# Layer 0's units multiply x1 by the upper half of the last layer's W1

### Which function is being tuned?

```python
x = _layernorm(x + _L0_gnn_ref(x, edge_attr_128, edge_index, ...), axis=-1)   # x1
x = _layernorm(x + _L1_gnn_ref(x, edge_index, ...), axis=-1)

def _L1_gnn_ref(node_feat, edge_index, W1, b1, W2, b2):
    src, dst = (edge_index[0], edge_index[1])
    msgs = node_feat[src]
    agg = jax.ops.segment_sum(msgs, dst, num_segments=n)
    deg = jax.ops.segment_sum(jnp.ones_like(dst, ...), dst, num_segments=n)
    agg = agg / jnp.maximum(deg, 1.0)[:, None]
    h = jnp.concatenate([node_feat, agg], axis=-1)
    h = jax.nn.relu(h @ W1 + b1)          # W1 is 256x128: upper half for node_feat, lower for agg
    h = jax.nn.relu(h @ W2 + b2)
    return h
```

### What does the change do?

For each unit of layer 0, once x1 is turned into xT1_u, one more sub-step (step 9) multiplies it by the upper half of W1 into ps_u, and ScalarE copies the product over xT1_u. That is stored in x1T_d, one step later than before (10 instead of 9). The load of xT_u moves from step -4 to -3. In a last unit TensorE makes only the product with the lower half; VectorE adds the loaded part to it, in a new sub-step k=1, into the loaded buffer, and ScalarE's ReLU reads that buffer instead of PSUM.

```diff
--- before.py
+++ after.py
@@ -110,7 +110,7 @@
 
 
 VISITS_AT = {s: [i for i, v in enumerate(VISITS) if v[0] == s] for s, d, lo, hi in VISITS}
-UNIT_AT = {s0 + k: (u, k) for u, (lo, hi, s0) in enumerate(UNITS) for k in range(-4, U_LEN + 1)}
+UNIT_AT = {s0 + k: (u, k) for u, (lo, hi, s0) in enumerate(UNITS) for k in range(-3, U_LEN + 2)}
 LAST_VISIT = [max(i for i, (s, d, b0, b1) in enumerate(VISITS) if 112 * d - SLACK < P * hi) for lo, hi in LAST_UNITS]
 L_STEPS = (0, 2, 3, 5, 8, 9, 10)
 
@@ -657,6 +657,7 @@
     u_xT_in, u_hidden, u_silu, u_out, u_scaled, u_skip, u_sum, u_sd, u_rs, u_x1, u_hi, u_lo, u_tr, u_xT = (
         sem(f"un_{n}") for n in ("xT_in", "hidden", "silu", "out", "scaled", "skip", "sum", "sd", "rs", "x1", "hi", "lo",
                                  "tr", "xT"))
+    u_pre, u_half, l_sum = sem("un_pre"), sem("un_half"), sem("l_sum")
     u_dv, x1_out, x1T_out = sem("un_parts"), sem("x1_out"), sem("x1T_out")
 
     either = iter((l1_mm, u_xT_in, u_hidden, u_silu, u_out, u_scaled, u_skip, u_sum, u_sd, u_rs, u_x1, u_hi, u_lo, u_tr, u_xT,
@@ -787,7 +788,7 @@
 
         def unit_loads(s):
 
-            u = unit_at(s, -4)
+            u = unit_at(s, -3)
             if u is not None:
                 cols, n = columns(u)
                 if u > 0:
@@ -798,10 +799,10 @@
                 cols, n = columns(u)
                 sp.wait_ge(u_x1, u + 1)
                 sp.dma_start(v["x1_d"][cols, :].rearrange("(j p) n -> p j n", p=P), x_u[:, 0:n, :]).then_inc(x1_out, 16)
-            u = unit_at(s, 9)
+            u = unit_at(s, 10)
             if u is not None:
                 cols, n = columns(u)
-                sp.wait_ge(u_xT, u + 1)
+                sp.wait_ge(u_half, u + 1)
                 sp.dma_start(v["x1T_d"][:, cols], xT1_u[:, 0:n * P]).then_inc(x1T_out, 16)
 
         def unit_degrees(s):
@@ -880,7 +881,7 @@
             pool.wait_ge(x1_out, 16 * (u + 1))
             pool.wait_ge(x1T_out, 16 * (u + 1))
             if w >= RL:
-                pool.wait_ge(l_hidden, w - RL + 1)
+                pool.wait_ge(l_relu, w - RL + 1)
                 pool.wait_ge(l_z, w - RL + 1)
             pool.dma_start(xT_l[r][:, 0:n * P], v["x1T_d"][:, cols]).then_inc(l_xT_in[r], 16)
             pool.dma_start(x_l[r].rearrange("p (j n) -> p j n", n=D)[:, 0:n, :],
@@ -1111,6 +1112,11 @@
                 dve.wait_ge(changed, CHANGE["visit", LAST_VISIT[w]])
                 dve.wait_ge(dg_io, 64 * (1 + next(u for u, (b0, b1, s0) in enumerate(UNITS) if LAST_UNITS[w][1] <= b1)))
                 V.tensor_tensor(sumT[:, cols], sumT[:, cols], deg[:, cols], ALU.mult).then_inc(l_mean, 1)
+            if k == 1:
+                n, half = last_columns(w)[1], xT_l[w % RL]
+                dve.wait_ge(l_hidden, w + 1)
+                dve.wait_ge(l_xT_in[w % RL], 16 * (w // RL + 1))
+                V.tensor_tensor(half[:, 0:n * P], ps_h[w % 2][:, 0:n * P], half[:, 0:n * P], ALU.add).then_inc(l_sum, 1)
             if k == 3:
                 n, x = last_columns(w)[1], w % 2
                 z = z_l[w % RZ].rearrange("p (j n) -> p j n", n=D)[:, 0:n, :]
@@ -1267,7 +1273,7 @@
                 pe.wait_ge(changed, CHANGE["sums", s // GQ - 1])
                 pe.wait_ge(u_xT_in, 16 * (u + 1))
                 if u > 0:
-                    pe.wait_ge(u_xT, u)
+                    pe.wait_ge(u_half, u)
                 T.matmul(o, wagg[:], sumT[:, cols], start=True, stop=False)
                 T.matmul(o, bagg[:], deg[0:1, cols], start=False, stop=False)
                 T.matmul(o, u1a[:], xT_u[:, 0:n * P], start=False, stop=True).then_inc(u_hidden, 1)
@@ -1300,6 +1306,13 @@
                 for j in range(n):
                     last = T.matmul(ps_u[:, j * D:(j + 1) * D], x_u[:, j, :], ident[:], is_transpose=True, start=True, stop=True)
                 last.then_inc(u_tr, 1)
+            u = unit_at(s, 9)
+            if u is not None:
+                cols, n = columns(u)
+                if u == 0:
+                    pe.wait_ge(v["l1_in"], 64)
+                pe.wait_ge(u_xT, u + 1)
+                T.matmul(ps_u[:, 0:n * P], w1[:, 0, :], xT1_u[:, 0:n * P], start=True, stop=True).then_inc(u_pre, 1)
 
         def last_step(w, k):
 
@@ -1312,11 +1325,9 @@
                     pe.wait_ge(pre_add, NQ)
                     pe.wait_ge(cnt_copy, NQ)
                 if w >= 2:
-                    pe.wait_ge(l_relu, w - 1)
-                pe.wait_ge(l_xT_in[w % RL], 16 * (w // RL + 1))
-                T.matmul(o, w1[:, 0, :], xT_l[w % RL][:, 0:n * P], start=True, stop=False)
+                    pe.wait_ge(l_sum, w - 1)
                 pe.wait_ge(l_mean, w + 1)
-                T.matmul(o, w1[:, 1, :], sumT[:, cols], start=False, stop=True).then_inc(l_hidden, 1)
+                T.matmul(o, w1[:, 1, :], sumT[:, cols], start=True, stop=True).then_inc(l_hidden, 1)
             if k == 2:
                 n, x = last_columns(w)[1], w % 2
                 pe.wait_ge(l_relu, w + 1)
@@ -1455,17 +1466,20 @@
                 if u > 0:
                     act.wait_ge(x1T_out, 16 * u)
                 A.activation(xT1_u[:, 0:n * P], ps_u[:, 0:n * P], ACT.Copy).then_inc(u_xT, 1)
+            u = unit_at(s, 9)
+            if u is not None:
+                n = columns(u)[1]
+                act.wait_ge(u_pre, u + 1)
+                A.activation(xT1_u[:, 0:n * P], ps_u[:, 0:n * P], ACT.Copy).then_inc(u_half, 1)
 
         def last_step(w, k):
 
             if k == 1:
                 n, x = last_columns(w)[1], w % 2
-                act.wait_ge(l_hidden, w + 1)
-                if w == 0:
-                    act.wait_ge(silu, NQ)
+                act.wait_ge(l_sum, w + 1)
                 if w >= 2:
                     act.wait_ge(l_y, w - 1)
-                A.activation(hT_l[x][:, 0:n * P], ps_h[x][:, 0:n * P], ACT.Relu, bias=b1_sb[:, 0:1]).then_inc(l_relu, 1)
+                A.activation(hT_l[x][:, 0:n * P], xT_l[w % RL][:, 0:n * P], ACT.Relu, bias=b1_sb[:, 0:1]).then_inc(l_relu, 1)
             if k == 4:
                 n, x = last_columns(w)[1], w % 2
                 act.wait_ge(l_var, w + 1)
```

### What does the profiler show before the change?

The page is one execution under the profiler, slowest core; times in us unless marked ns, Lnnn a source line. Parts: engine busy times, 40 slices in busy tenths (PEclk is TensorE's granted clock), DMA queues, the critical chain, the costliest instruction groups (busy, mean ns, idle before and its releaser), DMA issues.

```text
span 2129.6 us, 58406 instructions
## 1 busy us (share of the span) xinstructions
PE 1909.5 (90%) x19559; PEld 1710.2 (80%) x19559; DVE 1674.9 (79%) x5684; ACT 1459.4 (69%) x3771; POOL 1513.4 (71%) x1620
## 2 busy tenths in 40 slices
PE   5798988988898998898998999999989999999895
PEld 5687777877787887788887888988979889889773
DVE  7598887877787787787887888888877888887555
ACT  4577776776586676676776677777777677767414
POOL 7677777777777777777777777777777777777310
PEclk8899997998898999999999999999999999999998
DMA  8577776676677686778787788888889888988882
GB/s 276 153 213 216 196 230 192 187 226 186 202 218 227 188 237 192 240 223 249 210 266 220 215 255 256 231 275 232 260 219 286 263 252 238 278 270 277 272 270 65
DMA packets 305362, 487.73 MB, mean 229 GB/s; under 512 B 121343, under 2 KB 183945, under 8 KB 305057
## 3 DMA queue, kind: packets, MB, share of 16 engines
q10 hardware_dynamic: 94161, 245.05, 35.5%
q1 hardware_dynamic: 158895, 129.93, 21.1%
q0 software_dynamic: 52000, 108.96, 19.6%
HBM read 375.62 MB, written 108.13 MB: 227 GB/s over the span
## 4 chain that ended last, share of the span: by engine, by line
POOL 48%; issue 18%; PE 16%; DVE 8%; DMA 6%; ACT 2%; ACTq 1%; DVEq 1%; SPq 0%; POOLq 0%
POOL gath L899 48%; DMA gath<-P_d,src_i 4%; PE ps_l L1257 4%; PE ps_pre L1200 3%; PE ps_cnt L1221 3%; DVE edgeK L961 2%; PE ps_sum L1241 2%; DVE pre L974 1%; DVE edgeL L959 1%; ACT counts L1363 1%; DMA A_v<-A_d 1%; PE ps_pre L1207 1%; DVE sumT L1007 1%; PE ps_pq L442 0%; PE ps_pre L1319 0%
## 5 line engine op out<-in xcount | busy, mean ns | idle before, releaser
L899 POOL DMA_INDIRECT gath<-P_d,src_i x1527 | 1447.6, 948 | 473.0 <-issue 451.4
L961 DVE TENSOR_SCALAR edgeK<-iotaK,key 128x500 bf16<-128x500 f16 (+1 forms) x1564 | 666.9, 486 | 0.0
L1200 PE MATMUL ps_pre<-wc,eT_c 128*128 128x128 f32 x3128 | 613.6, 318 | 1.9 <-issue 1.9
L1221 PE MATMUL ps_cnt<-edgeK,edgeL 128*128 128x250 bf16 (+1 forms) x3128 | 482.1, 302 | 90.3 <-ACT counts L1363 49.7
L1200 PEld LDWEIGHTS ps_pre<-wc,eT_c 128*128 128x128 f32 x3128 | 508.7, 204 | 24.0 <-issue 2.0
L1363 ACT ACTIVATE counts<-ps_cnt 128x1000 bf16<-128x1000 f32 x391 | 404.4, 1034 | 174.6 <-issue 90.6
L1241 PE MATMUL ps_sum<-edgeN,h 128*128 128x40 f32 x3128 | 420.3, 285 | 46.8 <-ACT h L1419 46.7
L1241 PEld LDWEIGHTS ps_sum<-edgeN,h 128*128 128x128 f32 x3128 | 389.8, 196 | 70.5 <-ACT h L1419 58.2
L974 DVE TENSOR_TENSOR pre<-ps_pre,gath 128x512 f32<-128x512 f32 x384 | 260.9, 680 | 234.1 <-DMA gath<-P_d,src_i 169.0
L1221 PEld LDWEIGHTS ps_cnt<-edgeK,edgeL 128*128 128x128 bf16 x3128 | 289.5, 101 | 160.8 <-DVE edgeK L961 72.6
L1419 ACT ACTIVATE h<-pre 128x512 f32<-128x512 f32 x391 | 243.7, 623 | 231.3 <-DVE pre L974 219.6
(11 more groups left out here) (184 smaller groups left out, 1369.8 us busy)
## 6 DMA issues: line engine op xcount, KB each, us to landing
eT_c<-eT ACTq DMA_DIRECT2D x193, 512.0 KB
A_d<-counts ACTq DMA_DIRECT2D x168, 384.0 KB
rel_c<-rel_d ACTq DMA_DIRECT2D x193, 240.0 KB
A_v<-A_d SPq DMA_DIRECT2D x68, 448.0 KB
A_v<-A_d SPq DMA_DIRECT2D x97, 256.0 KB
gath<-P_d,src_i POOLq DMA_INDIRECT x1535
A_d<-counts ACTq DMA_DIRECT2D x56, 416.0 KB
A_v<-A_d SPq DMA_DIRECT2D x33, 384.0 KB
```

The source lines that it names most:

```text
L899: pool.indirect_dma_start(gath[:, r, t * D:(t + 1) * D], None, v["P_d"], bass.IndirectOffsetOnAxis(ap=src_i[g % RS][:, c:c + 1], axis=0)). ...
L961: last = V.tensor_scalar(edgeK[x][:, ROFF[j]:ROFF[j] + A2 * w], iotaK[j][:, :, 0:A2 * w // KR], key[k][:, q * QT + j:q * QT + j + 1], None ...
L1200: T.matmul(o, eT_c[c % RE][:, e0:e0 + P], wc[:], start=True, stop=False)
L1221: last = T.matmul(o[:, :, w0:w0 + w], edgeL[x][:, j, 0:P], r, start=(j == 0), stop=(j == QT - 1 and q == 0), skip_group_check=True)
```

### How long did it take before?

| | before |
|---|---|
| median of three runs | 2134.17 us |
| the profiled execution's own time | 2131.41 us |
| its span | 2129.6 us |
| TensorE matmul busy | 1909.5 us (90%) |
| VectorE busy | 1674.9 us (79%) |
| GpSimd busy | 1513.4 us (71%) |
| ScalarE busy | 1459.4 us (69%) |
| granted TensorE clock, mean | 0.942 |
| chain that ended last, by engine | GpSimd 48%, issue 18%, TensorE 16%, VectorE 8%, DMA 6% |

### Faster or slower?

Run time went up by 0.51%.

| | before | after |
|---|---|---|
| median | 2133.88 us (10 runs, 2127.29 to 2135.44) | 2142.45 us (9 runs, 2141.99 to 2149.03) |
| ratio, 95% interval | | 1.0051 (1.0039 to 1.0063) |
| profiled execution, its own time | 2131.41 us | 2140.45 us |
| its span | 2129.6 us | 2138.7 us |
| first ReLU of the last units | 2048.72 us | 2049.11 us |

What follows compares the result with a forecast made beforehand. After the last gather, TensorE was taken to bound 2045 to 2070 us, share the limit with VectorE to 2094, then alternate with ScalarE. 5 + 3.5 + 0.5 + 1 = +10 us on 2134 gave 2144 us, range 2136 to 2152.

Steps and rivals of the forecast that it cites:

- The new loop at the end: Last four or five units: output product, residual and statistics, addition, ReLU, handovers, about 4.9 us against 3.76; +5 us.
- The stretch up to 2094 us: First eight last units: about +0.5 us net for the first four, +3.5 us for four more through VectorE's visits.
- the estimate of 0.9 us for each unit: Four units in the stretch up to 2094 us: VectorE adds up visits between steps, +0.9 us each, +3.5 together.
- Layer 0's products and copies: Layer 0's seventeen units: some 10 us of TensorE products and 8 us of copies, mostly beside the gather chain; +1 us.
- The strongest way to the other side: Last units: addition finds VectorE free, eight removed products gained, 7 us, for 2127 us; faster by over 0.2% got 0.05.
- the nearest row: VectorE's addition of 512 columns in the last units: about 0.70 us, by the PSUM read of the same width.
- a tie in durations: Each last unit: 0.86 us taken from TensorE against an addition of about 0.70 us on VectorE, one for the other.

### Why the prediction of 2144 us was right in its sum and wrong in some of its terms

The last units are the thirteen units of the last layer behind the edges, numbered 0 to 12; stretches are counted between their ReLUs. The main cause of the loss is a wait: in each last unit the ReLU now waits for an addition that VectorE's program order puts behind the residual and statistics of the unit before, and these wait for that unit's output product. At the full TensorE clock this loop takes 4.71 us, measured with spare products (products whose result nobody reads) that kept TensorE busy in its waits, against 3.78 before. The clock adds to it: TensorE, with less work and longer waits, was granted 0.70 of its clock from unit 7 to unit 12, against 1.00 before. Forecast were +10 us in a range of 2136 to 2152; measured were 2142.45 against 2133.88 us, +8.6. The mechanism at the end was foreseen; that the sum came so close is in part luck, as the terms show. Their sizes come from one trace of each kernel.

- **The new loop at the end, +5 us: right.** It was put at 4.9 us and took 4.71, through the pieces that were named: output product, residual and statistics, addition, ReLU. From unit 7 to unit 12 the loop cost 5.1 us with the clock held at 1.00 (23.18 against 18.06 us). With the mean and the addition moved ahead of the statistics, and the clock held, the same stretch took 20.11 us, though the ReLU still waited for an addition in every unit: 3.1 of the 5.1 us were the place in the order. That it is the waiting, more than VectorE's work, also shows in the total: with the addition made but awaited by nobody the kernel took 2138.63 us (ratio 1.0020, 1.0008 to 1.0032), against 1.0051 (1.0039 to 1.0063) for the change.
- **The clock: a term that the sum lacked.** Every duration of TensorE's was taken from rows at a granted clock of 1.00. In the stretch from unit 7 to unit 12 the fall cost 2.8 us (25.95 us at a granted clock of 0.70 against 23.18 at 1.00, with spare products in TensorE's waits): the eight output products took up to 1.72 us instead of 0.89. The Trainium skill, page "TensorE: Matmul & The Clock Gate", section "Part 1: The HAM clock gate", says that a gate in front of the array passes half of the pulses or all, by how busy the engine has been of late. The trace agrees: the shortest of the output product groups behind unit 7 took 0.91 us and the longest 1.72, nearly twice as much, and with TensorE busy for 17.62 of 23.18 us instead of 15.12 of 25.95 the clock stayed at 1.00.
- **The stretch up to 2094 us, +0.5 us for the first four units and +3.5 for the next four: too large in sum, and the wrong way round.** From the first ReLU to unit 7 it was +2.1 us (49.75 against 47.63). The first four units alone, to the ReLU of unit 3, made +3.2 us (22.16 against 18.96), all of it between units 2 and 3 (9.22 against 5.89): TensorE's saving did not pay the addition back there. The chain runs through the sums of visits that stand ahead of the addition on VectorE, and with spare products and the clock at 1.00 the distance was 9.22 us too, but 6.61 us with the addition made and awaited by nobody. From unit 3 to unit 7 it was -1.1 us (27.59 against 28.67). Until unit 4 it had grown to +6.2 us (32.30 against 26.06), and 4.1 us of that came back by unit 7, in a stretch where TensorE and VectorE had both had waits before (12.70 and 9.46 of 15 us busy from 2070 to 2085). That these waits took up part of the longer chain is my reading and was not tested; the estimate of 0.9 us for each unit left them out.
- **Layer 0's products and copies, +1 us: not told from nothing.** With these alone the kernel took 2133.72 us, ratio 1.0004 (0.9993 to 1.0015), which allows the +1 as well; the first ReLU came 0.06 us later than before. The store of the last unit's x1T_d, issued 10 us later, met no one who waited either.
- **The end behind the last ReLU: not in the sum,** and 1.3 us shorter than before (13.9 against 15.2 us).
- **The strongest way to the other side, the removed products all gained, 2127 us: wrong even on its own terms.** With the product removed and nothing added at all, the kernel took 2136.09 us, no faster than before (ratio 1.0012, 0.9999 to 1.0025). Behind unit 7 TensorE's clock was 0.50 for two periods, and the ReLUs came 4.78 and 4.80 us apart instead of 3.76 and 3.78. With the clock back at 0.98 the next two came 2.96 and 3.77 us apart against 3.79 and 3.78: the second waited for ScalarE's scalings, which come behind the statistics. From the first ReLU to unit 7 nothing was gained either (47.75 against 47.63 us).

The errors nearly cancel, which is luck: 2.8 us for the clock were missing, while 1.5 us too much stood ahead of unit 7 (4.0 against 2.1 and the 0.4 of the first ReLU), 1 us for layer 0 that the traces do not show, and 1.3 us were won behind the last ReLU. The addition itself was sized well: it took 0.66 us, by the nearest row 0.70. The Trainium skill, page "VectorE: DVE Perf Modes", section "The TRN2 errata", gives 691 ns for an addition of 512 float32; the mean on SBUF operands, a multiplication of this size, took 0.69 us here, and the addition that reads PSUM 0.66.

What stays open: with the mean and the addition moved ahead of the statistics and spare products beside, the last units gained 5.5 us on the changed kernel (84.1 against 89.6 us from the first ReLU to the end), but the first ReLU came 6.6 us later in that trace and the total was no better, 2143.35 us. With the addition alone moved, the kernel took 2148.95 us, the first ReLU came 3.8 us late and the rest took 90.6 us. So no total time shows what the better order is worth.

### What carries over to other kernels?

Before an operation is moved to another engine, write down where it will stand in that engine's program, and follow what stands ahead of it back to its own wait: a tie in durations (0.86 us for 0.7) became a loop of 4.7 us instead of 3.8. And before work is taken from TensorE where its waits are already a quarter of the time, price what is left at half the clock too, and look for the next path: in this kernel removing the upper half's product lengthened two periods from 3.8 to 4.8 us at half the clock, and of the two periods of the same work behind them only one became shorter, 2.96 us.

### What did the runs show of the hardware?

The removal of a product made its chain longer, which was not expected. In the kernel before TensorE was busy for 6.37 of 9 us and 6.44 of 8 us at a granted clock of 1.00. With the product removed and ReLU reading PSUM it had waited for 1.96 us and for 1.27 us, with one product of 1.10 us between, and was then granted 0.50 over 9.58 us, with products of 1.72 us instead of 0.87 and waits of 0.78 us between units; over the next 9.68 us it was granted 0.98. With spare products in the waits of the changed kernel it was busy for 7.60 of 9 us, at 1.00, and the period came out as 4.71 or 4.72 us four times in a row. With one spare product for each unit and the new order on VectorE it was busy for 13.73 of 20.11 us, at 1.00 too.
